# Edge tables built between the token tiles, bucket sums by halves, fewer waits and checks in the edge loops, and the slice exponential ahead of the normalising

**Profile.** The page is one execution under the profiler, slowest core; times in us unless marked ns, Lnnn a source line. Parts: engine busy times, 40 slices in busy tenths (PEclk is TensorE's granted clock), DMA queues, the critical chain, the costliest instruction groups (busy, mean ns, idle before and its releaser), DMA issues. The chain is left out here.

```text
span 2463.1 us, 49633 instructions
## 1 busy us (share of the span) xinstructions
PE 1842.1 (75%) x10673; PEld 1417.0 (58%) x10674; DVE 1665.0 (68%) x3774; ACT 587.3 (24%) x1112; POOL 1480.8 (60%) x1509
## 2 busy tenths in 40 slices
PE   4957843878888888377747888888886999158993
PEld 2426732656556555255633766666664676158993
DVE  6549896767777777866435777777776566776664
ACT  3310000111111111133001333333331222116661
POOL 1677743777777772777764777777774110307881
PEclk8978975787877787599878999999998999568997
DMA  3102203444444443100002444344344000332225
GB/s 106 34 18 88 79 16 107 108 107 109 110 108 108 109 105 46 37 1 1 1 14 63 107 104 105 103 105 104 104 106 81 1 0 1 98 112 78 85 85 185
DMA packets 218750, 187.10 MB, mean 76 GB/s; under 512 B 152955, under 2 KB 182909, under 8 KB 218368
## 3 DMA queue, kind: packets, MB, share of 16 engines
q0 software_dynamic: 58624, 126.32, 18.9%
q1 hardware_dynamic: 156858, 56.29, 9.2%
q10 hardware_dynamic: 3142, 3.20, 0.4%
HBM read 159.96 MB, written 25.70 MB: 75 GB/s over the span
## 5 line engine op out<-in xcount | busy, mean ns | idle before, releaser
L921 POOL DMA_INDIRECT p_rows<-tab_gat_rows,p_rec x416 | 415.9, 1000 | 188.1 <-issue 117.7
L177 POOL DMA_INDIRECT tab_rec_src<-p_pair,p_place x392 | 418.8, 1068 | 137.8 <-issue 114.7
L1632 POOL DMA_INDIRECT p_rows<-tab_msg_rows,p_rec x416 | 400.0, 961 | 153.7 <-issue 125.9
L1097 PE MATMUL banks<-p_msg,p_hot 128*128 128x264 f32 x832 | 308.7, 518 | 2.2 <-DVE large L988 2.2
L1764 PE MATMUL banks<-large,p_hot_t 128*128 x832 | 210.1, 396 | 92.3 <-DVE p_msg L1672 88.3
L1683 DVE TENSOR_TENSOR large<-large,banks 128x257 f32 x416 | 174.1, 418 | 138.1 <-issue 115.9
L1764 PEld LDWEIGHTS banks<-large,p_hot_t 128*128 128x128 f32 x832 | 151.8, 192 | 149.5 <-issue 132.4
L1097 PEld LDWEIGHTS banks<-p_msg,p_hot 128*128 128x128 f32 x832 | 187.2, 253 | 85.6 <-DVE large L988 52.5
L1774 PE MATMUL banks<-p_msg,p_hot 128*128 128x257 f32 x832 | 202.0, 385 | 3.8 <-DVE large L1683 3.8
L988 DVE TENSOR_TENSOR large<-large,banks 128x264 f32 x416 | 178.0, 428 | 29.6 <-PE banks L1097 2.7
L1039 ACT COPY p_hot_t<-banks 128x512 f32<-128x512 f32 x104 | 61.0, 586 | 505.1 <-PE banks L1076 412.3
(11 more groups left out here) (481 smaller groups left out, 3867.0 us busy)
## 6 DMA issues: line engine op xcount, KB each, us to landing
p_low<-tab_low_rows SPq DMA_DIRECT2D x14, 896.0 KB
p_rec<-tab_rec_gat SPq DMA_DIRECT2D x416, 9.0 KB
p_rows<-tab_gat_rows,p_rec POOLq DMA_INDIRECT x416, 2.8
p_rec<-tab_rec_src SPq DMA_DIRECT2D x416, 1.0 KB
p_rows<-tab_msg_rows,p_rec POOLq DMA_INDIRECT x416, 2.8
tab_rec_src<-p_pair,p_place POOLq DMA_INDIRECT x392
p_w_l<-in_e_w SPq DMA_DIRECT2D x8, 512.0 KB
p_w<-in_e_w SPq DMA_DIRECT2D x8, 512.0 KB
```

The lines of the kernel that those rows point to most:

```text
L177: nc.gpsimd.indirect_dma_start(table[0:EP, :], bass.IndirectOffsetOnAxis(ap=place[:, s, j:j + 1], axis=0), pair[:, s, j, :], None).then_in ...
L921: nc.gpsimd.indirect_dma_start(rows[:, s, :], None, t["gat_rows"][:, :], bass.IndirectOffsetOnAxis(ap=rec[:, s, 0:1], axis=0)).then_inc(ro ...
L1097: nc.tensor.matmul(k.ps[:, 4 + n, 0:W], hot[:, c * BATCH + n, :], msg[:, c, n, :], start=True, stop=True).then_inc(multiplied, 1)
L1632: nc.gpsimd.indirect_dma_start(rows[:, s, :], None, t["msg_rows"][:, :], bass.IndirectOffsetOnAxis(ap=rec[:, s, 0:1], axis=0)).then_inc(ro ...
```

**Timings so far.**

| | us |
|---|---|
| median of 3 runs | 2462.95 (2461.89 to 2466.55) |
| the profiled execution: its own time, its span | 2465.13, 2463.1 |
| busy: PE, PEld, DVE, POOL, ACT | 1842.1, 1417.0, 1665.0, 1480.8, 587.3 |
| `front`, on POOL: first copy of a scatter group, last scatter issued | 101.47, 346.33 |
| `front`, on DVE: last work begins | 382.83 |
| `gat_edges`, on DVE: first work begins | 398.87 |
| `message_tables`, on DVE: first work begins | 1281.96 |
| `message_edges`, on DVE: first work begins | 1341.13 |

**Computes.**

```
def _L0_gnn_ref(h, src, dst, ...):                 # 3125 nodes x 256, 50000 edges, 8 heads
    h = h @ W_lin + b_lin
    feat = (h @ W_gat).reshape(N, 8, 32)
    el = sum(feat * attn_l, -1); er = sum(feat * attn_r, -1)
    e = leaky_relu(el[src] + er[dst], 0.2)
    e = exp(e - segment_max(e, dst)[dst])
    a = e / segment_sum(e, dst)[dst]
    out = segment_sum(feat[src] * a[:, :, None], dst)
    return h + leaky_relu(out + gat_bias, 0.01)
def _L0_ffn_ref(x, ...):                           # slice attention, 8 heads of 64 slices
    slice_weights = softmax((x_mid @ W_slice + b_slice) / temp, -1)
    slice_token = einsum('bhnc,bhng->bhgc', fx_mid, slice_weights) / ...
    ...                                            # attention between slices, back to tokens
def _L1_gnn_ref(x, edge_index, ...):               # row, col = src, dst
    msgs = silu(cat(x[row], x[col]) @ W1.T + b1) @ W2.T + b2
    agg = segment_sum(msgs, row) / count           # then a gated update of the nodes
x = x + _L0_gnn_ref(layernorm(x), ...)
x = x + _L0_ffn_ref(layernorm(x), ...)
x = x + _L1_gnn_ref(layernorm(x), ...)
x = x + _L1_ffn_ref(layernorm(x), ...)             # 8 experts, top 2
```

**Modification.** Six things change. The sums of the ranks over the 25 buckets are formed by adding halves instead of one strided reduction. The counting by destination bucket moves ahead of VectorE's additions for tiles 12 to 24, and the two rounds of the tables are spread between those additions, with TensorE's part between its last projections. The mask for the looks is made before the last eviction is waited for. The scatter groups are split 13, 12 and 3. In both edge loops one semaphore serves four record loads, or two gathers, GpSimd waits and signals once for each batch, and the loads of tile numbers and start offsets lose their run-time bounds check. In `slice_attention` ScalarE takes the exponential before the normalising of the next tile.

```
-SENT_BY_SCORES, SENT_BY_SLICES, SENT_BY_MESSAGES = (0, 12), (12, 26), (26, EC // SEND)
+SENT_BY_SCORES, SENT_BY_SLICES, SENT_BY_MESSAGES = (0, 13), (13, 25), (25, EC // SEND)
...
-                step(nc.vector.tensor_reduce(pos[:], rank[:, :, 1:].rearrange("p b j -> p j b"), AX, ALU.add))
-                nc.vector.tensor_copy(k.pos_i[:], pos[:]).then_inc(positions_ready, 1)
+                for h in (12, 6, 3):
+                    step(nc.vector.tensor_tensor(rank[:, 0:h, 1:], rank[:, 0:h, 1:], rank[:, h:2 * h, 1:], ALU.add))
+                for b in (1, 2):
+                    step(nc.vector.tensor_tensor(rank[:, 0, 1:], rank[:, 0, 1:], rank[:, b, 1:], ALU.add))
+                nc.vector.tensor_tensor(k.pos_i[:], rank[:, 0, 1:], rank[:, NT - 1, 1:], ALU.add).then_inc(positions_ready, 1)
...
-                dve.wait_ge(added, EARLY)
-                for i in range(EARLY, NT):
-                    xsl = k.xs[:, bass.ts(i, D)]
-                    dve.wait_ge(left, i + 1)
-                    nc.vector.tensor_tensor(xsl, xsl, linear[:, i % 4, :], ALU.add).then_inc(added, 1)
...
+                add_linear(EARLY, 15)
+                nc.vector.tensor_copy(rec3[:, :, 0], k.src_i[:]).then_inc(rec_ready, 1)
+                nc.vector.tensor_copy(rec3[:, :, 1].bitcast(F32), k.dst_f[:]).then_inc(rec_ready, 1)
+                count_tiles(0)
+                add_linear(15, 17)
+                mark_grid(0)
+                add_linear(17, 18)
+                fill_tables(0, k.base_dst, k.start_dst, k.tile_dst)
+                add_linear(18, 20)
+                count_tiles(1)
+                add_linear(20, 21)
+                mark_grid(1)
+                add_linear(21, 22)
+                fill_tables(1, k.base_src, k.start_src, k.tile_src)
...
+                add_linear(22, NT)
+                step(nc.vector.tensor_tensor(mask, k.iota[:, 0:NA].unsqueeze(1).to_broadcast([P, EC, NA]),
+                                             high_f[:].unsqueeze(2).to_broadcast([P, EC, NA]), ALU.is_equal))
+                dve.wait_ge(left, NT)
...
-                staggered(pe, [(turn, 0), (project, 1)])
...
+                turn(0, 0)
+                for i in range(NT):
+                    if i < NT - 1:
+                        turn(i + 1, (i + 1) % 4)
+                    project(i, i % 4)
+                    if i in (16, 21):
+                        size_tiles(i // 21)
+                    if i in (18, 22):
+                        sum_tiles(i // 22)
+                    if i in (19, 23):
+                        spread_tiles(i // 23)
...
                     for s in range(SLOTS):
-                        pool.wait_ge(rec_landed[s], 16 * (g + 1))
-                        pool.sem_inc(started, 1)
+                        if s % BATCH == 0:
+                            pool.wait_ge(rec_landed[s // BATCH], 16 * BATCH * (g + 1))
+                            pool.sem_inc(started, 1)
...
-                    for s in range(s0, s0 + BATCH):
-                        dve.wait_ge(rec_landed[s], 16 * (g + 1))
+                    dve.wait_ge(rec_landed[c], 16 * BATCH * (g + 1))
...
-                    dve.wait_ge(row_landed[s], 16 * (g + 1))
-                    dve.wait_ge(row_landed[s + 1], 16 * (g + 1))
+                    dve.wait_ge(row_landed[s // 2], 32 * (g + 1))
...
-                        k.tile_dst[0:1, bass.ds(q, BATCH)], engines=(DVE,), min_val=0, max_val=NT - 1)[1]
+                        k.tile_dst[0:1, bass.ds(q, BATCH)], engines=(DVE,), min_val=0, max_val=NT - 1,
+                        skip_runtime_bounds_check_because="the table of tiles is cut to them where it is made")[1]
...
-                staggered(act, [(copy_turned, 2), (keep_turned, 4), (norm_row, 0), (exponents, 3)])
+                staggered(act, [(copy_turned, 2), (keep_turned, 4), (exponents, 3), (norm_row, 0)])
```

More of the change, by code:

```diff
@@ L55 @@
 assert LOOKS * LOOK == EC and LOOKS % 2 == 0 and PICKS * PICK == LOOK and PICK * NA * H1 <= 512
-SENT_BY_SCORES, SENT_BY_SLICES, SENT_BY_MESSAGES = (0, 12), (12, 26), (26, EC // SEND)
-assert EC % SEND == 0 and all(a % 2 == 0 == b % 2 for a, b in (SENT_BY_SCORES, SENT_BY_SLICES, SENT_BY_MESSAGES))
+SENT_BY_SCORES, SENT_BY_SLICES, SENT_BY_MESSAGES = (0, 13), (13, 25), (25, EC // SEND)
+assert EC % SEND == 0
 assert NT % U == 0 and EC % 28 == 0 and EREST < EC
@@ L165, in send_edges, with group @@
     place, pair = sender.place, sender.pair
-    with pool.Fori(0, (last - first) // 2) as g:
-        for s in range(2):
[L168 to L181, removed]
+    pairs, odd = divmod(last - first, 2)
+    def group(c, s, g):
+        pool.wait_ge(sent[s], 16 * SEND * g)
+        nc.gpsimd.tensor_copy(place[:, s, :], k.pos_i[:, bass.ts(c, SEND)]).then_inc(placed, 1)
+        nc.gpsimd.tensor_copy(pair[:, s, :, :].rearrange("p j c -> p (j c)"),
+                              k.edge_rec[:, bass.ts(c, 2 * SEND)]).then_inc(placed, 1)
+        pool.wait_ge(placed, 4 * g + (2 * s + 2))
+        pool.sem_inc(sender.scattering, 1)
+        for j in range(SEND):
+            nc.gpsimd.indirect_dma_start(
+                table[0:EP, :], bass.IndirectOffsetOnAxis(ap=place[:, s, j:j + 1], axis=0),
+                pair[:, s, j, :], None).then_inc(sent[s], 16)
+    with pool.Fori(0, pairs) as g:
+        for s in range(2):
+            group(2 * g + (first + s), s, g)
+    if odd:
+        group(last - 1, 0, pairs)
+    pool.wait_ge(sent[0], 16 * SEND * (pairs + odd))
+    pool.wait_ge(sent[1], 16 * SEND * pairs)
 def staggered(engine, stages):
@@ L428, in front @@
         bkt_i, bkt = sb("bucket_i", [P, EC], I32), sb("bucket", [P, EC])
-        junk, pos = sb("junk", [P, EC]), sb("pos", [P, EC])
+        junk = sb("junk", [P, EC])
+        assert NT == 25
         first_space, second_space = sb("first_space", [P, NT * ROOM]), sb("second_space", [P, NT * ROOM])
@@ L577, in _, with add_linear, count_tiles @@
                 dve.sem_inc(counted, 1)
-                dve.wait_ge(added, NT)
-                dve.wait_ge(left, NT)
                 rec3 = rec.rearrange("p (j c) -> p j c", c=RW)
[L582 to L588, removed]
+                dve.wait_ge(added, EARLY)
+                def add_linear(first, past):
+                    for i in range(first, past):
+                        xsl = k.xs[:, bass.ts(i, D)]
+                        dve.wait_ge(left, i + 1)
+                        nc.vector.tensor_tensor(xsl, xsl, linear[:, i % 4, :], ALU.add).then_inc(added, 1)
+                def count_tiles(n):
                     dve.wait_ge(sized, n + 1)
-                    step(nc.vector.tensor_scalar(small[0:NT, 0:1], k.ps[0:NT, 0, 0:1], float(P - 1), None, ALU.add))
+                    size = k.ps[0:NT, 6, ST:ST + 1]
+                    step(nc.vector.tensor_scalar(small[0:NT, 0:1], size, float(P - 1), None, ALU.add))
                     step(nc.vector.tensor_copy(small_i[0:NT, 0:1], small[0:NT, 0:1]))
@@ L596, in _, with mark_grid, fill_tables @@
                     step(nc.vector.scalar_tensor_tensor(out=small[0:NT, 2:3], in0=small[0:NT, 1:2], scalar=-float(P),
-                                                        in1=k.ps[0:NT, 0, 0:1], op0=ALU.mult, op1=ALU.add))
+                                                        in1=size, op0=ALU.mult, op1=ALU.add))
                     nc.vector.tensor_scalar(vrow[:], k.ones[0:NT, :], small[0:NT, 2:3], None,
                                             ALU.mult).then_inc(tiles_ready, 1)
+                def mark_grid(n):
                     dve.wait_ge(cum_ready, n + 1)
-                    nc.vector.tensor_scalar(grid[:], iota_q[0:NT, :], k.ps[0:NT, 3, 0:1], None,
+                    nc.vector.tensor_scalar(grid[:], iota_q[0:NT, :], k.ps[0:NT, 7, ST:ST + 1], None,
                                             ALU.is_ge).then_inc(grid_ready, 1)
+                def fill_tables(n, base, start, tile):
                     dve.wait_ge(table_ready, n + 1)
-                    step(nc.vector.tensor_scalar(base[:], k.ps[:, 4, 0:ST], float(NT - 1), None, ALU.min))
+                    step(nc.vector.tensor_scalar(base[:], k.ps[:, 6, 0:ST], float(NT - 1), None, ALU.min))
                     step(nc.vector.tensor_copy(tile[:], base[0:1, :]))
@@ L818, in project, with size_tiles, sum_tiles, spread_tiles @@
                                      stop=True).then_inc(product, 1)
-                staggered(pe, [(turn, 0), (project, 1)])
[L822 to L825, removed]
+                def size_tiles(n):
+                    pe.wait_ge(counted, 2)
                     if n:
-                        pe.wait_ge(table_ready, 1)
-                    nc.tensor.matmul(k.ps[0:NT, 0, 0:1], counts[:, n, :], k.ones[:, 0:1], start=True,
+                        pe.wait_ge(tables_filled, 1)
+                    nc.tensor.matmul(k.ps[0:NT, 6, ST:ST + 1], counts[:, n, :], k.ones[:, 0:1], start=True,
                                      stop=True).then_inc(sized, 1)
+                def sum_tiles(n):
```

(42 more changed lines are left out.)

11 lines of the change are left out of this document (7 added, 4 removed).

**Forecast.** Each stage was taken to end with its slowest engine, so gains were summed by stages: 26 (front) + 40 (slices) - 5 (messages) + 8 (edge loops) = 69 us, giving 2394 us, range 2374 to 2418.

**Effect.** Change in run time: -2.3%.

The changed kernel takes 2407.74 us (median of 4 runs, 2407.14 to 2410.67) against 2464.75 us of the kernel before on the same chip (2461.89 to 2470.14): a ratio of 0.9769, with a 95% interval of 0.9749 to 0.9788. The spans of the two profiled executions, 2463.1 and 2406.1 us, differ by 57.0 us.

A forecast was written before the change was run, and what follows sets the result against it.

The forecast's parts named there:

- Slices: `slice_attention`: two scatter groups fewer take 40.8 us off GpSimd, exponential first gains about 1 us a tile; stage about 40 us shorter.
- The third group of the message stage: Message stage: the third scatter group put there costs back about 5 us.
- Front: Before the edge loops: VectorE ends about 29 us sooner, but GpSimd's thirteenth scatter group or the records' store limits the gain to 26 us.
- TensorE's share: Front's tile loop: TensorE, full there, gets about 5 us of small products for the tables, an estimate.
- Edge loops: Both edge loops: GpSimd paces them, dropped waits and signals free nothing there, VectorE's and TensorE's shorter steps run behind; 8 us together.
- The way to the other side: Whole kernel: table handshakes stall the tile ring, TensorE's clock falls, scatter groups outlast stages; about 2468 us; chance of slower 0.02.

**Why the prediction was right in its sum, and where it was wrong.**

**The outcome.** The time fell by 57 us, and 40 of these came from the slice stage. The main cause is that two of GpSimd's groups of 14 scatters left that stage, whose end they had set: with 14 groups in it the stage takes 293 us whether VectorE is done in 267 or in 246 us, with 12 groups and VectorE done in 242 us it takes 254. By the spans of the profiled executions, putting the split 12, 14, 2 back costs 27 us (the kernel then takes 2436.1 us), putting the old order of exponential and normalising back 13 us (2420.5 us), the tables behind the tiles 13 us (2420.8 us), the old edge loops 4 us (2412.8 us). By the ratios to the kernel before, with intervals of some 0.2% either way, the four come out at 34, 16, 14 and 10 us, in the same order. That the four costs by the spans add up to 57 us is chance: putting the split back costs 39 us in the slice stage and gives 7 back in the front, and 13 of the 39 are those that the old order of the exponential loses as well. Twenty-seven of the 40 us were there for the moved groups alone, the time that VectorE had sat idle before; the next 13 need the exponential as well.

**Slices: right, in mechanism and size.** It was forecast that two groups of scatters fewer take 40.8 us off GpSimd, that the exponential, put first, gains 1 us a tile, and that the stage gains 40 us. The stage gained 39.9; a tile's period fell from 5.72 to 4.55 us. The third group of the message stage was put at 5 us; the stage grew by 2.9.

**Front: the mis-sized term.** With the tables moved between the tiles and a thirteenth group of scatters taken in, the front was put at 26 us of gain, GpSimd ending at about 370 us; it gained 10.9. That GpSimd, and no longer VectorE, would set the end was right. Its end was wrong: the sum carried 20.4 us a group over from the kernel before, but the scans and the last maximum on VectorE, which began as the last scatter was issued before, now ran beside the twelfth group and the start of the thirteenth and held them up. These two took 24.8 and 23.0 us, after the first eleven had begun and ended some 2 us later than before. GpSimd and VectorE at the end of the changed front, and the store of the records on SyncE:

```profile
358.56 1.45 POOL L177 DMA_INDIRECT tab_rec_src<-p_pair,p_place  x1 [0.30 <-issue]
360.20 3.43 DVE L731 TENSOR_TENSOR p_first_space<-p_second_space 128x3136 f32<-128x3136 f32 x1
360.31 4.15 POOL L177 DMA_INDIRECT tab_rec_src<-p_pair,p_place  x1 [0.30 <-issue]
363.73 0.35 SPq L517 DMA_DIRECT2D tab_rec_gat<-p_first_space  x1
...
377.39 0.95 POOL L177 DMA_INDIRECT tab_rec_src<-p_pair,p_place  x1 [0.30 <-issue]
```

A scatter takes 0.96 us when nothing holds it up; one took 4.15 beside a VectorE operation of 3.43 us with two SBUF inputs, which before the change came 36 us after the last scatter. The last scatter ended at 378.3 us, 8 later than forecast, and the next stage began 9.7 us after that. What fills these 9.7 us (the landing of the scatters, the barrier) was not taken apart; the sum had left 3 us for it. VectorE was done 22.6 us sooner than before the change, and the stage ended 10.9 us sooner: 12 us were lost to GpSimd. With the tables put back behind the last tile, and the thirteenth group kept, VectorE was done 26 us later and the stage ended 14.6 us later (2420.8 us).

TensorE's share was also too small: 5 us were allowed for the tables' products in the tile loop, and the last addition came 9.8 us later. In this profile the products themselves take 4 us in all, within what was allowed, and the tile loop was some 2 us late before the first of them; the other 4 us are a tile after the first round and the last tile, which ran at a lower clock. TensorE's rows around the first round:

```profile
130.34 1.88 PE L840 MATMUL banks<-p_w_all,p_xt 128*128 128x512 f32 x4
...
134.00 0.94 PE L863 MATMUL banks<-p_grid,ones 25*128 25x416 f32 x2
134.78 1.21 PE L864 MATMUL banks<-p_grid,p_vrow 25*128 25x416 f32 x2
...
136.39 2.97 PE L840 MATMUL banks<-p_w_all,p_xt 128*128 128x512 f32 x4
```

The granted clock, as a share of 2.4 GHz, is 1.00 between 130 and 134 us, 0.64 between 134 and 138, where these two products of 25 rows ran, and 0.93 between 138 and 142; after the second round it was 0.70 and then 0.50 while the last tile ran. The same four matmuls of a tile took 2.97 instead of 1.88 us. This did not reach the end of the stage, since GpSimd's last scatter came 15 us after VectorE's end. It can: in four of the five other runs with the tables between the tiles the last addition came at 168.6 to 171.2 us instead of 162.5, and with twelve groups in the front VectorE's later end delayed the stage.

**Edge loops: about the right size, for the wrong reason in the first.** It was said that GpSimd paces both loops, so that shorter instruction streams on VectorE and TensorE run behind it, and 8 us were allowed for both; 8.1 us were measured, 7.2 of them in the second loop. That fewer waits and signals free nothing on GpSimd was right, its "issue" time in the first loop went from 117.7 to 126.4 us. In the second loop GpSimd did set the pace: between 1400 and 1850 us before the change its gathers waited for nothing but "issue". But before the change the first loop was paced by VectorE and TensorE: GpSimd issued its last gather at 950 us and the stage went on to 988, VectorE waited 65.6 us for its own instruction stream between 430 and 900 us, and its products that read the rows waited 0.5 us for anything. The change took the 65.6 us away (3.6 us are left in the same stretch), and the loop should have become shorter. It did not, since the gathers became slower, 1.07 instead of 1.00 us, and now set the pace. No operation of VectorE grew: VectorE, now waiting for each pair of rows, runs its two large operations more often where the next gather starts, and a gather that starts inside one waits for its end (126 of 385 gathers took over 1.1 us, 44 of 345 before). Shown by the run in which these operations read one input from PSUM: gathers of 0.945 us, the stage 538 us instead of 588, the kernel 2358.0 us. With the old loops the same edit made the gathers as fast and the kernel slower (2449.5 against 2412.8 us), for the edit adds steps to VectorE's own stream and faster gathers give nothing back there. So each half of the pair, shorter streams or gathers that are not held up, is worth nothing or less alone in the first loop; together they are worth some 50 us, which this change left lying.

**The way to the other side**, six handshakes that each stall the ring of tiles and scatter groups that outlast their stages, was put at 2468 us and happened in small: the clock fell, which did not reach the end of the stage, the thirteenth group outlasted VectorE's work in the front, which cost 15 us against the forecast, and the third group lengthened the message stage by 2.9 us.

**What to carry to other kernels.**

Before a stage's gain is counted, look at what its other engines would wait for next: here the slice stage gave all it was asked for because the second-slowest engine was made shorter too, the front gave less than half, and the first edge loop nothing that can be told from noise. Work that is moved in time keeps its own duration, but not that of its neighbours: the 20.4 us for a group of scatters, measured beside one neighbour, became 24.8 beside another. And when an engine's rows have two lengths (0.95 and 1.3 us for the same gather), sort them by what ran beside their start before believing their mean.

**What the runs showed of the hardware that was not expected.**

In these runs an indirect DMA on GpSimd that starts inside a VectorE operation with two SBUF inputs waits for that operation's end: 0.95 us alone, 1.31 us with 0.5 us of it left, 4.15 us beside one of 3.43 us. One that starts together with the operation does not wait (25 gathers, mean 0.946 us). An operation of the same length with one input in PSUM does not hold it up (416 gathers, mean 945 ns, none of those between 430 and 900 us over 1.05 us). The Trainium skill says that a VectorE instruction with two SBUF inputs contends with a GpSimd instruction that reads SBUF (SBUF — State Buffer, "Who interferes with whom"), and the trace agrees. The same section infers that `tensor_tensor` does not stall a DMA, as the generating of descriptors needs the other interface; there the measured gathers decide: the indirect DMA as a whole was held up.

TensorE ran matmuls without a gap at a granted clock of 1.00, its level of 2.4 GHz; in the 4 us that begin with two products of 25 rows the clock averaged 0.64, so part of them ran at the level of 1.2 GHz. What brought it down was not taken apart.
